# One more semaphore wait ahead of the second scatter of each pair of expert blocks

### Which function is being tuned?

```python
x = x + xattn(layernorm(x), ctx_1024, W_qkv, W_out, b_out)
# ffn on xt = layernorm(x), tokens x 128
logits = xt @ Wg.T + bg
top_vals, top_idx = top_k(logits, 2)
rw = softmax(top_vals)
gu = einsum('th,ehf->tef', xt, Wgu) + bgu
gate = minimum(gu[..., ::2], 7.0); up = clip(gu[..., 1::2], -7.0, 7.0)
gated = (up + 1.0) * gate * sigmoid(gate * 1.702)
out_e = einsum('tef,efh->teh', gated, Wd) + bd
x = x + einsum('teh,te->th', out_e, cw)   # cw: rw at the two chosen experts, 0 elsewhere
```

### Which lines change?

GpSimd waits, before the second scatter of a pair, for `h_ok` to reach q as well, at most 40. At GpSimd's step q the scatter is that of pair q-5, and `h_ok` reaches q when VectorE has written `hidden` of pair q-1, which it does in its own step q+1. Inside the loop `wait_alone` also adds one increment of the semaphore `carrier`, which carries the wait.

```diff
@@ -751,6 +751,8 @@
                 if block_live(q, 5):
                     for t in range(2):
                         wait_alone(pool, "z_ok", q * 2 - 9 + t)
+                        if t == 1:
+                            wait_alone(pool, "h_ok", min(q, BPAIRS) if isinstance(q, int) else q)
                         to = rows_in[:, (u + NBUF - 5) % NBUF, t, P + 1:ROW].bitcast(U32)
                         nc.gpsimd.indirect_dma_start(
                             out=results, out_offset=bass.IndirectOffsetOnAxis(ap=to, axis=0),
```

### What did one profiled run look like?

How to read it: one execution, slowest core, us unless ns; L and a number is a source line. 1 busy time by engine, 2 the same in 40 slices (tenths; PEclk the granted TensorE clock), 3 DMA queues, 4 the chain that set the end, 5 groups by cost and what they waited for, 6 DMA issues and landing times.

```text
span 627.0 us, 20486 instructions
## 1 busy us (share of the span) xinstructions
PE 537.3 (86%) x6805; PEld 455.5 (73%) x6806; DVE 538.2 (86%) x1526; ACT 491.9 (78%) x1423; POOL 444.6 (71%) x555
## 2 busy tenths in 40 slices
PE   0589999999999999999999999999845989898800
PEld 0358989888898998988889989898742766666500
DVE  5778999999999999999999999999965777777515
ACT  0569999999899999999999999999842666676600
POOL 7174856778797988989889898886264277777730
PEclk9988999999999999999999999999966999999955
DMA  9688231229306384732841661476011343332149
GB/s 258 185 306 309 41 70 26 44 53 314 80 12 169 95 279 114 284 78 54 283 106 23 203 200 40 100 270 150 10 29 49 90 109 94 97 91 80 41 125 277
DMA packets 76820, 82.14 MB, mean 131 GB/s; under 512 B 8324, under 2 KB 56476, under 8 KB 76724
## 3 DMA queue, kind: packets, MB, share of 16 engines
q1 hardware_dynamic: 63124, 68.13, 37.7%
q0 software_dynamic: 4608, 8.47, 4.2%
q10 hardware_dynamic: 8992, 4.30, 2.5%
HBM read 19.35 MB, written 46.84 MB: 106 GB/s over the span
## 4 chain that ended last, share of the span: by engine, by line
PE 63%; DVE 13%; issue 7%; ACT 7%; DMA 5%; POOL 3%; SPq 2%; ACTq 1%; POOLq 0%; DVEq 0%
PE bank L1156 14%; PE bank L1157 14%; PE bank L1158 14%; PE bank L1252 7%; PE bank L1302 4%; PE bank L1327 3%; PE bank L1335 2%; DMA ctx_sb<-results 2%; ACT probs L525 2%; DMA ctx_sb<-in_ctx_dram 2%; PE bank L1384 2%; DVE qmax L979 1%; PE bank L1362 1%; DVE w_d L948 1%; DVE v L824 1%
## 5 line engine op out<-in xcount | busy, mean ns | idle before, releaser
L525 ACT ACTIVATE probs<-bank,nbias 128x128 f32<-128x128 f32 x512 | 146.0, 368 | 4.1
L755 POOL DMA_INDIRECT results<-z,stage x80 | 80.3, 1003 | 41.2 <-ACT z L570 23.2
L1000 DVE TENSOR_TENSOR pT<-bank,pT 128x512 f16<-128x512 f32 x128 | 87.1, 680 | 6.6 <-ACT pT L537 5.4
L979 DVE TENSOR_REDUCE qmax<-bank 128x4 f32<-128x512 f32 x128 | 86.8, 678 | 0.0
L1157 PE MATMUL bank<-keys,q_pad 128*128 128x128 f16 x480 | 86.6, 219 | 0.0
L1158 PE MATMUL bank<-keys,q_pad 128*128 128x128 f16 x480 | 86.6, 219 | 0.0
L1156 PE MATMUL bank<-keys,q_pad 128*128 128x128 f16 x480 | 86.6, 219 | 0.0
L537 ACT ACTIVATE pT<-bank 128x512 f16<-128x512 f32 x128 | 78.1, 611 | 5.4 <-PE bank L1252 5.3
L1252 PE MATMUL bank<-ident,probs 128*128 128x128 f32 x512 | 79.3, 278 | 1.4 <-DVE pT L1000 1.4
L698 POOL DMA_INDIRECT places<-payload,slots x64 | 64.8, 1012 | 20.0 <-issue 16.9
L1156 PE MATMUL bank<-xT,w_qkv 128*128 128x256 f16 x256 | 71.3, 279 | 3.7 <-DVE xT L819 1.8
(11 more groups left out here) (220 smaller groups left out, 2012.0 us busy)
## 6 DMA issues: line engine op xcount, KB each, us to landing
places<-z SPq DMA_DIRECT2D x8, 4160.0 KB, 14.7
q_pad<-q_nat SPq DMA_DIRECT2D x120, 128.0 KB, 2.4
stage<-places SPq DMA_DIRECT2D x80, 65.0 KB, 1.9
ctx_sb<-results SPq DMA_DIRECT2D x16, 256.0 KB, 5.3
ctx_sb<-in_ctx_dram ACTq DMA_DIRECT2D x4, 512.0 KB, 10.6
stage<-in_L_ffn_Wgu_dram SPq DMA_DIRECT2D x1, 2048.0 KB, 9.0
out_dram<-x_sb ACTq DMA_DIRECT2D x8, 256.0 KB, 5.2
stage<-in_L_xattn_W_qkv_dram SPq DMA_DIRECT2D x3, 512.0 KB, 6.7
```

The lines of the kernel that those rows point to most:

```text
L525: last = nc.scalar.activation(probs[:, b, k, :], score_bank[b][:, k * P:(k + 1) * P], ACT.Exp, bias=nbias[:, b, k:k + 1], scale=exp_scale)
L755: nc.gpsimd.indirect_dma_start(out=results, out_offset=bass.IndirectOffsetOnAxis(ap=to, axis=0), in_=z[:, (u - 5) % NZ, t, :], in_offset=None,
L979: nc.vector.tensor_reduce(qmax[:, r % 2, :], score_bank[r % 2][:, :].rearrange("p (h k) -> p h k", h=4), AX.X, ALU.max).then_inc(s["qmax_o ...
L1000: nc.vector.tensor_tensor(pT[:, r % 2, LO, :], pt_bank[:, :], pT[:, r % 2, HI, :], ALU.subtract).then_inc(s["pt_lo"], 1)
```

### How fast was the old version?

| | value |
|---|---|
| median of 3 runs | 627.58 us |
| the profiled execution's own time | 628.78 us |
| its span | 627.0 us |
| TensorE busy | 537.3 us (86%) |
| VectorE busy | 538.2 us (86%) |
| GpSimd busy | 444.6 us (71%) |
| ScalarE busy | 491.9 us (78%) |
| first and last scatter to `results` start | 496.00 and 600.88 us |
| mean granted TensorE clock | 0.952 |

### What was expected?

GpSimd's scatters were taken to set the end of the expert stage, saturated from 555.22 us. The start of 627.58 us plus 1.7 us for the new wait, with no saving, gave 629.3 us, range 626.9 to 631.6 us.

### Did it help?

About level: a run takes 0.4% more time than it did.

The kernel with the change takes 630.73 us (median of 18 runs, 629.39 to 633.38), the kernel before 628.11 us in the same comparison (18 runs). The ratio is 1.004, 95% interval 1.0028 to 1.0052, so the change costs 2.5 us, between 1.8 and 3.3 us. The ratio on record is not the quotient of the two medians; where the two differ, here and in the experiments, the text goes by the ratio and its interval. The median of the kernel before is 0.53 us higher over these 18 runs than over the 3 that the prediction started from (627.58 us).

The account below looks back on a forecast made before the run.

Parts of the forecast that it names:

- A wait behind 555 us moves the end one for one; earlier ones vanish.: Expert stage, GpSimd saturated from 555.22 to 600.88 us: unabsorbed waits there delay the end fully; earlier ones cost nothing.
- 0.87 us from a semaphore to the scatter that waited for it, hence 1.73 us at pair 22.: Pair 22's second scatter: `hidden` of pair 26 ends at 557.36 us, plus 0.87 us gives 558.23 us, 1.73 us later.
- After it GpSimd lags enough that the later products come in time.: GpSimd after pair 22: later products arrive in time and other engines keep pace, leaving 1.7 us in the sum.
- the term: The new wait's addition to the kernel's time through GpSimd's scatters in the expert stage: 1.7 us.
- The long scatters.: GpSimd's few scatters taking up to 1.24 us might become fewer or more, within a microsecond; no saving seen.
- The rival of a longer issue gap: GpSimd, all 40 pairs: another 0.30 us a pair, period 2.87 us, end near 636 us; slower by over 0.5%: 0.16.

### Why was the prediction right in its mechanism, and short in its size?

**What the change costs, and where.** The change makes GpSimd wait, before the second scatter of a pair, for VectorE's product of the step behind. The main cause of the 2.5 us (ratio 1.004, 1.0028 to 1.0052) is that this holds GpSimd up behind 555 us, where it has no idle time left to make up for it: by 1.7 us for the lateness of the products, and by more than a microsecond more because one scatter's slow hand-over, hidden before, now runs in the open. The step that the prediction had too small is this second part. From its first scatter to its last GpSimd takes 107.86 us instead of 104.88, while the `z` that it scatters is written at the old pace (98.90 us from first to last against 98.59 us). With the wait moved one step earlier, and every new instruction kept, the kernel took 628.45 us against 628.47 us before (ratio 0.9997, 0.9985 to 1.0009); with the wait one step later it took 634.18 us. So it is the moment that GpSimd waits for, not the instructions.

**"A wait behind 555 us moves the end one for one; earlier ones vanish."** Right. With the wait in force for pairs 0 to 18 alone the ratio was 0.9997 (0.9983 to 1.0011), since the idle times that GpSimd had before 555.22 us took it back. With it in force only for pairs 31 to 34 the ratio was 1.0019 (1.0005 to 1.0032), and GpSimd's time from first to last scatter, its stretch, grew by 1.53 us, about the 1.4 us that the waits held.

**"0.87 us from a semaphore to the scatter that waited for it, hence 1.73 us at pair 22."** Right. The 0.87 us rested on an end of `z` that was estimated. After the change the scatters that wait for a product start 0.85 to 0.86 us behind its end, the second of pair 22 among them (556.82 and 557.67 us). With the wait in force for every pair but one, pair 24, GpSimd's stretch grew by 1.61 us and the time by 1.1 us (0.4 to 1.8): this is the predicted cost.

**"After it GpSimd lags enough that the later products come in time."** This is the step that was short. It holds only as long as every scatter starts 0.85 us behind its product. The sum asked whether a product comes in time for the engine; it must come in time for the engine's sequencer, which hands scatters over ahead of the engine. From the sequencer's `MOVE` for a scatter to its next record, the hand-over usually takes 0.515 us. For the second scatter of pair 24 it takes 2.03 us, in the trace of every kernel here. In the kernel before it ran behind scatters still going and left an idle time of 0.30 us. With the change it starts only when the product of pair 28 is there, and the scatter starts 2.36 us behind that product instead of 0.85 us. By the trace of the kernel before, that product (561.97 + 0.42 us) and 0.85 us come 1.17 us after the scatter's old start of 562.07 us; with the other 1.52 us of the hand-over it is 2.7 us, more than the 1.73 us of pair 22. The larger of the two counts, not their sum, so the term should have been 2.7 us (2.9 us by the trace of the kernel after), against 2.98 us measured in the trace.

Two experiments show it. With the wait in force for pair 24 alone the kernel took 2.3 us more than before (1.4 to 3.1) and GpSimd's stretch 2.65 us more; leaving out only that pair brought the stretch back from 107.86 to 106.49 us.

**The size.** The forecast of 629.3 us lies 1.4 us below the measured 630.73 us. 0.53 us of that is the starting point, 627.58 us from 3 runs where 18 give 628.11 us; the other 0.9 us is the term: 1.7 us for a change that costs 2.5 us by the ratio (1.8 to 3.3) and 2.6 us by the medians. That the change stayed within 0.5% was close: it is 0.40%, and the interval reaches 0.52%.

**The long scatters.** The prediction priced the few scatters that take over 0.98 us within a microsecond either way. They became a little shorter: their excess over 0.98 us sums to 1.98 us before and 1.33 us after. That is no saving of the change that can be told from chance; in other kernels here it ranged from 1.2 us to 2.6 us.

**The rival of a longer issue gap (another 0.30 us a pair, near 636 us).** It did not come about. Scatters that wait for nothing still follow each other by 0.30 us, and the kernel whose additional wait never had to hold was as fast as before.

### What carries over to other kernels?

For an engine that is saturated up to the end of a stage, find its last idle time longer than its least. Here a wait ahead of that was absorbed (as far as the idle time there was long enough), and a wait behind it was paid in full. A new wait is not only as long as the lateness of what it waits for. It also stops the sequencer from running ahead. So look in the old trace, on the sequencer's own records, for slow hand-overs hidden behind work that is still going; here a single wait in front of one of them cost nearly as much as all forty (2.3 against 2.5 us).

### What did the runs show of the hardware that was not expected?

One hand-over of an indirect DMA to GpSimd, the 50th of the 80 scatters of this stage, takes the sequencer 2.03 us instead of 0.515 us. It is the same scatter and the same duration in all eight traces, whatever the waits around it. The other hand-overs inside the loop (pairs 7 to 30) took 0.83 us at most; in the unrolled steps ahead of the loop and behind it they can't be read this way, since the sequencer's next record there stands behind a wait. In none of the traces did the instruction queues move a packet between 545 and 569 us, and the long hand-over lies within that window in each. Why it is this one is open: it was not tried with another number of scatters or another code size.

A scatter that had to wait for its product starts 0.85 to 0.86 us behind the product's end: about 0.1 us to the sequencer's `MOVE`, 0.515 us of hand-over, and some 0.22 us to its start, while scatters in a row show only 0.30 us of idle time between them. The Trainium skill, "Perfetto Trace Analysis", section "Per-engine timelines", says that the propagation of a semaphore is not in the profile of an instruction. The trace agrees, but for a small part of the 0.86 us only: between the end of pair 28's product and the sequencer's next record there are 0.03 us that stand in no record (561.97 to 562.01 us, kernel after); the rest passes behind that record. The same section advises timing GpSimd's work from start to start; here the scatters' starts are 1.28 us apart, 0.98 us of it recorded as busy.
